# Two waits of GpSimd inside each chunk of scatters of a sort

**Profile.** How to read it: one execution, slowest core, us unless ns; L and a number is a source line. 1 busy time by engine, 2 the same in 40 slices (tenths; PEclk the granted TensorE clock), 3 DMA queues, 4 the chain that set the end, 5 groups by cost and what they waited for, 6 DMA issues and landing times. The chain is left out here.

```text
span 19563.2 us, 60317 instructions
## 1 busy us (share of the span) xinstructions
PE 2387.4 (12%) x17213; PEld 2041.6 (10%) x17213; DVE 8452.8 (43%) x6902; ACT 2681.6 (14%) x1744; POOL 13569.8 (69%) x13406
## 2 busy tenths in 40 slices
PE   1222223232222211111140000000000000000000
PEld 1111222222222200000030000000000000000000
DVE  6665777777767666666521101111112222222222
ACT  0000101001001122222221111111110000000000
POOL 6665666666666666666657777777776777777776
PEclk7555555555555555555565555555555555555555
DMA  3111111111111133333321111111113222222222
GB/s 68 47 42 46 59 52 52 60 52 57 54 52 60 57 103 103 102 98 96 99 78 48 44 48 48 48 48 47 44 47 38 45 49 49 49 49 49 45 49 48
DMA packets 611425, 1137.67 MB, mean 58 GB/s; under 512 B 329488, under 2 KB 381169, under 8 KB 569105
## 3 DMA queue, kind: packets, MB, share of 16 engines
q0 software_dynamic: 428736, 387.04, 11.3%
q10 hardware_dynamic: 33984, 425.89, 5.4%
q1 hardware_dynamic: 148368, 320.87, 5.0%
HBM read 613.19 MB, written 519.73 MB: 58 GB/s over the span
## 5 line engine op out<-in xcount | busy, mean ns | idle before, releaser
L883 POOL DMA_INDIRECT by_src<-H,sort_place_i x3224 | 3122.0, 968 | 1771.1 <-issue 990.7
L438 POOL DMA_INDIRECT rel_G<-rel_table,rel_idx x3224 | 3445.8, 1069 | 1163.0 <-issue 1040.0
L438 POOL DMA_INDIRECT att_G<-att_table,att_idx x3224 | 3445.5, 1069 | 1040.7 <-issue 1040.7
L438 POOL DMA_INDIRECT lead_rows<-h_table,wsum_idx x3104 | 2944.5, 949 | 1523.3 <-issue 934.1
L611 DVE SCALAR_TENSOR_TENSOR rel_Gf<-rel_Sf,rel_keep_first,rel_Gf 128x64 f32<-128x64 f32 x55 | 18.5, 336 | 3975.6 <-issue 2231.4
L585 DVE TENSOR_TENSOR_SCAN att_near<-att_near,er_in 128x60 f32<-128x60 f32 (+2 forms) x55 | 19.3, 352 | 3428.8 <-DMA att_G<-att_table,att_idx 3428.8
L1041 PE MATMUL pG<-sort_cnt,sort_lowT 128*128 128x98 f32 x6448 | 1315.5, 370 | 907.3 <-DVE sort_prod L938 872.7
L479 DVE TENSOR_TENSOR wsum_low<-iota_b,wsum_parts 128x3840 fp8e4<-128x3840 bf16 x216 | 891.9, 4129 | 1196.6 <-remote 996.9
L1041 PEld LDWEIGHTS pG<-sort_cnt,sort_lowT 128*128 128x128 f32 x6448 | 1197.9, 277 | 915.6 <-DVE sort_prod L938 880.6
L787 PE MATMUL wsum_C<-wsum_high,wsum_low 128*128 128x98 fp8e4 x6448 | 715.3, 257 | 3913.4 <-issue 3126.7
L938 DVE TENSOR_TENSOR sort_prod<-pG,sort_high 128x392 f32<-128x392 f32 x806 | 450.8, 565 | 1345.9 <-remote 932.7
(11 more groups left out here) (357 smaller groups left out, 7785.4 us busy)
## 6 DMA issues: line engine op xcount, KB each, us to landing
scan_att<-att_S ACTq DMA_DIRECT2D x53, 1980.0 KB
scan_wsum<-wsum_S ACTq DMA_DIRECT2D x53, 1920.0 KB
sort_keys<-key_rows SPq DMA_DIRECT2D x53, 1920.0 KB
scan_rel<-rel_S ACTq DMA_DIRECT2D x53, 1920.0 KB
scan_pool<-pool_S ACTq DMA_DIRECT2D x70, 1440.0 KB
pool_row<-by_src SPq DMA_DIRECT2D x35, 1485.0 KB
by_src<-H,sort_place_i POOLq DMA_INDIRECT x3224
rel_G<-rel_table,rel_idx POOLq DMA_INDIRECT x3224
```

The costliest lines, as they stand in the source:

```text
L438: pool.indirect_dma_start(out=G[s][:, j, :], out_offset=None, in_=table, in_offset=bass.IndirectOffsetOnAxis(ap=idx[s][:, j:j + 1], axis=0 ...
L883: pool.indirect_dma_start(out=by_src, out_offset=bass.IndirectOffsetOnAxis(ap=place_i[s][:, j:j + 1], axis=0), in_=row[s][:, j, :], in_off ...
```

**Timings so far.**

- median of 3 runs: 19567.25 us (19539.49 to 19575.64)
- profiled execution, span: 19565.02 us, 19563.2 us
- busy: GpSimd / VectorE / ScalarE / TensorE: 69% / 43% / 14% / 12%
- scatters of the sort (L883): 3224, from 1882.3 to 6747.3 us

**Reference program.**

```python
def _L1_gnn_ref(x, edge_index, edge_attr, u, batch, W1, b1, W2, b2):
    row = edge_index[0]
    seg_sum = jax.ops.segment_sum(edge_attr, row, num_segments=N)
    seg_max = jax.ops.segment_max(edge_attr, row, num_segments=N)
    cnt = jax.ops.segment_sum(jnp.ones((edge_attr.shape[0], 1)), row, num_segments=N)
    seg_mean = seg_sum / jnp.maximum(cnt, 1.0)
    h = jnp.concatenate([seg_sum, where(cnt > 0, seg_max, 0.0), seg_mean, u[batch]], axis=1)
    return jax.nn.relu(h @ W1 + b1) @ W2 + b2
```

**Patch.** Inside a chunk of scatters GpSimd waits twice, ahead of scatters 20 and 40, until VectorE has done 5 and 10 of the 15 steps of the next chunk. `placed` begins at 2, hence the "+ 2". The last chunk has no such waits.

```diff
                         for j in range(w):
+                            if k + 1 < NCH and j in (L // 3, 2 * L // 3):
+                                pool.wait_ge(placed, STEPS * (k + 1) + j * STEPS // L + 2)
                             pool.indirect_dma_start(
                                 out=by_src, out_offset=bass.IndirectOffsetOnAxis(ap=place_i[s][:, j:j + 1], axis=0),
                                 in_=row[s][:, j, :], in_offset=None).then_inc(scattered[s], 16)
```

**Predicted.** The prediction took VectorE to set the sort's pace: a period falling from 91 to 81 us saves 520 us over 52 chunks, about 40 us is given back at the end, hence 19090 us, range 18920 to 19480.

**After the run.** The kernel now needs 7.0% more time.

The changed kernel took 20924.57 us (20900.29 to 20949.21), the kernel before 19561.27 us in the same runs: a ratio of 1.0697, 95% interval 1.0685 to 1.0708. It is slower by 1363 us.

A forecast was written before the change was run, and what follows sets the result against it.

The forecast's parts named there:

- VectorE sets the pace and needs about 70 us of its own a chunk: In the sort: VectorE, not GpSimd, sets the pace; 51 us of one-hots and ranking plus about 19 us for 15 steps.
- The handovers from engine to engine come late when a burst is older than some 50 us: Inside the steps: PE, ACT and VectorE handovers come late after over some 50 us of unbroken scatters, more the longer the burst.
- Steps 6 to 15 run in 17 us of a young burst, a period of 81 us: After GpSimd's release at step five: these steps escape late handovers, about 17 us; a period falls from 91 to 81 us.
- The second wait, for ten steps, is passed already: Ahead of scatter 40 in each chunk: the wait should be passed already when GpSimd reaches it; no size of its own.
- The end takes 40 us of the gain back: At the sort's end: 40 scatters of the last full chunk remain when the last places are ready, giving back about 40 us.
- The strongest way to the other side: In the shifted burst: lateness follows step count, steps six to fifteen stall, period about 98 us, about 19960 us; slower 0.18.

**Why the prediction was wrong.**

**The cause.** The prediction was 19090 us, faster; the changed kernel took 20924.57 us. While GpSimd issues scatters, TensorE gets its instructions slowly: 48 tiny matmuls that nothing waits for, put under the scatters of the kernel before, made it 428 us slower, by making the steps behind them late. In a chunk VectorE spends 51 us on one-hots and ranking and then goes through 15 steps, in each of which TensorE counts and looks up, ScalarE copies and VectorE weighs. When a burst of scatters lies under the steps, the first of them, between one and seven in these runs, are on time, and the others are late until GpSimd stops. The added wait holds GpSimd back while it does no harm and lets 40 scatters go, 51 us without a break, just when VectorE needs steps 6 to 15 of TensorE. These steps ended 58 us after the release (4030.51 to 4088.53) where 17 were forecast. VectorE's next 51 us of one-hots and ranking can start only then, and GpSimd's next release needs five steps behind them. A period grew from 91 to 116 us, and the sort by 1326 us of the 1332 us by which the two profiled executions differ.

TensorE's idle time ahead of its counting matmuls that ended with no releaser to be seen grew from 393.7 to 1003.6 us over 51 chunks. With the same wait placed 20 scatters later, so that 20 scatters follow the release instead of 40, the kernel took 19649.88 us against 19635.02 for the kernel before. With the scatters from number 20 on left out and memsets of GpSimd in their place, a chunk took 71.6 us. TensorE's clock does not explain it: its granted mean in the sort was 0.59 of full speed before and 0.56 after, and TensorE's busy time there 1411 and 1359 us.

**VectorE sets the pace and needs about 70 us of its own a chunk: right.** Before, 60 scatters cost 76 us of a 91 us period and GpSimd idled 14.6 us. With the memsets in place of scatters a chunk took 71.6 us, of which VectorE idled 5.6 us ahead of its steps.

**The handovers from engine to engine come late when a burst is older than some 50 us: the step that failed.** In the kernel before, the lateness began 57 us into the burst, but VectorE's steps only began 50 us into it, and the first six of them were on time. This profile fits the age of the burst as well as the number of steps that TensorE had done in it. In the changed kernel ScalarE's copy of TensorE's counts came after a wait of 2.42 us under 6 us after the release, and of 17.07 us 36 us after it. The trace of before held a witness in the sort's first chunk, under gathers that GpSimd had begun at 1780.53:

```profile
1780.53 0.96 POOL L189 DMA_INDIRECT lead_rows<-h_table,src_all  x1 [0.75 <-issue]
...
1812.38 0.54 PE L1033 MATMUL pC<-sort_high,sort_low 128*128 128x98 bf16 x4
...
1825.63 0.48 ACT L992 COPY sort_cnt<-pC 128x392 f32<-128x392 f32 x1 [14.31 <-remote]
```

TensorE's second update is recorded at 1812.38, 32 us into that burst, and ScalarE copied it only at 1825.63.

**Steps 6 to 15 run in 17 us of a young burst, a period of 81 us: wrong with it.** Measured 58 us and 116.1 us. The sum of 81 us also allowed 13 us for the first five steps, against its own 19 us for all 15; in the changed kernel they took 7 us (4023.23 to the release at 4030.51).

**The second wait, for ten steps, is passed already: right.** GpSimd stopped for `placed` 53 times, once for each of 53 chunks. That it passes was read as harmless; it is what leaves the 40 scatters unbroken. With this wait asking for all steps of the next chunk, so that GpSimd stops after 20 scatters, the kernel took 19674.22 us against 19635.02 for the kernel before.

**The end takes 40 us of the gain back: right.** From the last places to the last scatter it was 56 us before (6692 to 6748) and 97 after (7979 to 8076): 32 scatters of the last full chunk, 41 us, were still to issue, where the prediction counted 40 of them.

**The strongest way to the other side, lateness by the number of steps with a period of 98 us and 19960 us: nearest to what happened, but mis-sized.** Its 98 us leave steps 6 to 15 some 17 us more than the 81 us of the forecast; measured they took 41 us more, 58 instead of 17. After the release GpSimd had 51 us of scatters to go, and the stall lasts as long as those. The number of steps is not the measure either, as the next paragraph shows.

**A further model fell as well.** After the result I took the first six steps of a chunk as free in any case and forecast 19170 us for a kernel with the second wait alone. It took 19702.28: steps had already run under the start of the burst, and in the next chunk only one to six were free, 2.5 on average. The 48 tiny matmuls had the same effect without any handover: three steps were free instead of six. 16 tiny copies of ScalarE in such a place cost nothing measurable (1.0005, 0.9995 to 1.0014). All this fits a stock of instructions that TensorE has at hand when the scatters begin and uses up, whatever they are; the stock itself is seen in no trace.

**What stays open.** With the tiny matmuls in place, the matmuls within one look-up, of which only the first has anything to wait for, came 1.4 to 2.8 us apart under the scatters. Why TensorE's instructions come late there isn't shown, nor whether the issue of the scatters or their transfers do it. The core's 16 DMA engines are on the mean nearly idle at the time, by the table of 5 us windows of the changed kernel (busy time and count of TensorE's matmuls, its weight loads, VectorE, ScalarE and GpSimd, then granted clock, DMA share, GB/s):

```profile
4065.00:4070.00 5.00, 2.30 (x12) 2.06 (x12) 0.00 (x0) 0.49 (x1) 3.82 (x4) 0.50 0.06 14
```

A mean share of 0.06 could hide one full engine among 16, but of the 40 slices of this window bytes move in only 9. The Trainium skill, "DMA: Bandwidth & Descriptors", section "Queues, rings and completion order", says that each DMA engine goes round the queues that have work for it, a packet at a time. In this window the trace shows no engine kept full by scatters, behind which a load of instructions would have to wait. Also open is why ScalarE sees a count of TensorE later than TensorE's own next matmuls are recorded: with the tiny matmuls in place, an update recorded at 4114.81 reached ScalarE at 4144.56.

**What to carry to other kernels.**

When a stall ends with another engine's burst, ask how long that burst will be where the change moves it: the price here was the number of scatters that the steps had above them after the release (1.27 us each), not the pause in front of it. A handshake that holds GpSimd back has to release it into a stretch in which the other engines run few, long instructions; here the 51 us of one-hots and ranking hide 40 scatters, and the steps hide hardly any. Where two explanations fit the same rows (age of the burst or number of steps), look for a place in the same trace where they part, such as a phase's first chunk, before summing up with one of them.

**What was not expected of the hardware.**

- While GpSimd issued indirect DMAs one every 1.27 us, the 8 matmuls of one look-up, with 48 tiny ones ahead of them, came 1.4 to 2.8 us apart; in the kernel before such 8 ran in 1.99 us. Memsets of GpSimd, 1.1 us each, did nothing of the kind (71.6 us a chunk).
- TensorE's handovers recovered 3 to 4 us after the end of the last scatter (before: begun at 4047.48, 0.97 us long, next step at 4051.51; changed: 4080.23 and 4084.77).
- How much TensorE did in a burst before it was late differed: seven steps of 24 matmul and weight-load records (168) in the kernel before, with a pause of 16 us among them; three steps, an update and 32 tiny matmuls (3 x 24 + 8 + 64 = 144) in the run that added those; about four steps (96) after the release in the changed kernel; two steps in the sort's first chunk, under gathers. No single number comes out of these.
- ScalarE, with 16 extra instructions under the scatters, showed no such shortage.
